# Next batch begun inside the last pair of heads, one transposition bank, and scores in 64-row tiles, in a four-layer transformer kernel

**Profiler page.** One profiled execution on the slowest core, in us unless ns is written; L12 is line 12 of the kernel. 1 busy time (PEld: TensorE's weight loads), 2 busy tenths in 40 slices (PEclk: granted clock), 3 DMA queues, 4 the chain that ended last, 5 costly groups with the idle time before them and its releaser, 6 DMA issues. The chain is left out here.

```text
span 2525.2 us, 45701 instructions
## 1 busy us (share of the span) xinstructions
PE 2377.4 (94%) x13516; PEld 1641.1 (65%) x13516; DVE 1752.0 (69%) x4418; ACT 1773.4 (70%) x3701; POOL 930.2 (37%) x806
## 2 busy tenths in 40 slices
PE   7999999998999999999999999989989999987998
PEld 3667666665666666665666666656666666656997
DVE  6768777676767676777767677767767776775124
ACT  5768777786867686877868686768768686844452
POOL 5434343433434344434334343425333443422000
PEclk8999999999999999999999999999999999998999
DMA  2000000001000000000000000000000000030000
GB/s 79 14 12 1 2 1 1 2 9 35 5 12 1 2 1 2 1 35 10 10 8 1 2 1 2 1 35 9 10 8 1 2 1 2 1 93 2 1 0 18
DMA packets 36409, 27.44 MB, mean 11 GB/s; under 512 B 10744, under 2 KB 32640, under 8 KB 35584
## 3 DMA queue, kind: packets, MB, share of 16 engines
q1 hardware_dynamic: 36096, 23.64, 3.4%
HBM read 22.59 MB, written 1.05 MB: 9 GB/s over the span
## 5 line engine op out<-in xcount | busy, mean ns | idle before, releaser
L738 DVE CUSTOM_DVE_ANT_0 prob<-bank,kr_bias 128x512 f32<-128x512 f32 x1024 | 693.7, 684 | 420.8 <-PE bank L922 413.8
L615 ACT ACTIVATE prob<-prob,neg_max 128x512 f32<-128x512 f32 x1024 | 738.1, 721 | 338.6 <-DVE neg_max L738 316.9
L526 POOL TENSOR_TENSOR k_lo<-k_sum,k_hi 64x512 fp32r<-64x512 f32 x512 | 654.7, 1279 | 533.4 <-DVE k_hi L731 503.3
L930 PE MATMUL bank<-ident,prob 128*128 128x128 f32 x4096 | 612.7, 273 | 20.8 <-DVE prob_t L745 18.9
L930 PEld LDWEIGHTS bank<-ident,prob 128*128 128x128 f32 x4096 | 499.5, 140 | 171.4 <-issue 28.7
L947 PE MATMUL bank<-prob_t,v_tok 128*64 128x512 f32 x2064 | 500.7, 609 | 0.8 <-DVE prob_t L745 0.8
L921 PE MATMUL bank<-k_hi,q_st 128*128 128x512 f32 x1024 | 481.2, 470 | 0.1
L922 PE MATMUL bank<-k_lo,q_st 128*128 128x512 f32 x1024 | 402.6, 393 | 0.0
L745 DVE COPY prob_t<-bank 128x512 f32<-128x512 f32 x512 | 351.2, 686 | 20.6 <-PE bank L930 20.6
L622 ACT ACTIVATE prob_t<-bank 128x512 f32<-128x512 f32 x512 | 300.1, 586 | 51.2 <-PE bank L930 48.4
L534 POOL COPY rec_wide<-rec 128x512 f32<-128x512 f32 x128 | 78.9, 616 | 631.7 <-DVE rec L751 631.7
(11 more groups left out here) (173 smaller groups left out, 2909.5 us busy)
## 6 DMA issues: line engine op xcount, KB each, us to landing
prob_t<-in_L_attn_W_qkv SPq DMA_DIRECT2D x4, 1024.0 KB, 4.9
o_w<-in_L_attn_W_o SPq DMA_DIRECT2D x5, 512.0 KB, 3.7
f_w<-in_L_attn_W_ff SPq DMA_DIRECT2D x10, 256.0 KB, 2.7
kr_feat<-in_L_attn_W_r SPq DMA_DIRECT2D x4, 512.0 KB, 3.2
prob_t<-in_L_attn_W_qkv SPq DMA_DIRECT2D x4, 512.0 KB, 5.9
kr_bias<-in_L_ffn_W SPq DMA_DIRECT2D x1, 2048.0 KB, 8.7
kr_bias<-in_L_ffn_W SPq DMA_DIRECT2D x4, 512.0 KB, 9.7
h_tok<-in_L_attn_x SPq DMA_DIRECT2D x4, 256.0 KB, 4.2
```

The costliest lines, as they stand in the source:

```text
L526: pool.tensor_tensor(k_lo[to, p % 2, a, :], k_sum[r, :], k_hi[r, p % 2, a, :].bitcast(F32), ALU.subtract)\
L615: act.activation(prob[:, j % N_PROB, :], prob[:, j % N_PROB, :], ACT.Exp, scale=-1.0, bias=neg_max[:, j % N_PROB:j % N_PROB + 1], accum_ou ...
L738: dve.tensor_tensor_reduce(prob[:, j % N_PROB, :], psS[j % 3][:], kr_bias[:, 2 * w + a, :], -SCALE, 3e38, ALU.add, ALU.min, neg_max[:, j % ...
L930: mm = pe.transpose(psT[j % 2][:, n * P:(n + 1) * P], prob[:, j % N_PROB, n * P:(n + 1) * P], ident[:])
```

**Timings so far.**

| what | value |
|---|---|
| median of 3 runs | 2535.68 us (2533.76 to 2541.27) |
| profiled execution, its own time | 2527.1 us |
| span of the profile | 2525.2 us |
| PE / VectorE / ScalarE / GpSimd busy | 94% / 69% / 70% / 37% |
| mean granted TensorE clock | 0.975 |
| one batch (1001.6 us to the last transposition before the next layer at 1131.5 us) | 130 us |
| busy in a stretch of 128 us inside one batch: PE, VectorE, ScalarE | 124.7, 96.5, 99.0 us |

**Reference program.**

```python
for i in range(L):                       # L = 4
    q, k, val = split(h @ W_qkv[i])      # b = 4, s = 512, H = 16, DH = 64
    kr = (r @ W_r[i]).reshape(s_len, H, DH)
    AC = einsum('bqhd,bkhd->bhqk', q + u, k)
    BD = einsum('bqhd,khd->bhqk', q + v, kr)
    prob = softmax((AC + BD) * inv_sqrt_d, axis=-1)
    vec = einsum('bhqk,bkhd->bqhd', prob, val).reshape(b, s_len, H * DH)
    h = layer_norm(h + vec @ W_o[i], ln1_g[i], ln1_b[i])
    ff = relu(h @ W_ff1[i] + b_ff1[i]) @ W_ff2[i] + b_ff2[i]
    h = layer_norm(ff, ln2_g[i], ln2_b[i])
```

**Modification.**

- The next batch's first projections, its first scores and its value projections are issued inside the last pair of heads of the batch before; only the first batch of a layer has a start of its own.
- Queries and keys of the two heads of a pair stay in their 64 rows. For two tiles (one of each head) there are three products of 64 rows each (high·high, high·low, low·high), in turn on the upper and lower rows and into two banks. The doubling of the keys on ScalarE is gone; the splits on ScalarE, VectorE and GpSimd work on 128 rows at once.
- There are four banks for scores and one for transpositions. Every turned tile goes into that one bank; VectorE copies tiles 0, 1, 4, 5 of a pair, ScalarE 2, 3, 6, 7.
- `prob_v` is in one piece after tile 5, in 16 matmuls of 256 columns instead of 8 of 512.
- Reciprocals are turned in 32x32 blocks on VectorE, written to memory by four DMAs, and read back, broadcast, by two.

```diff
...
-        q_st = sb("q_st", [P, 2, 2, S], F32R)
+        q_hi = sb("q_hi", [P, 2, S], F32R)
+        q_lo = sb("q_lo", [P, 2, S], F32R)
         k_sum = sb("k_sum", [P, S])
-        k_hi = sb("k_hi", [P, 2, 2, S], F32R)
-        k_lo = sb("k_lo", [P, 2, 2, S], F32R)
-        v_tok = sb("v_tok", [P, T, HP // 2 * P])
+        k_hi = sb("k_hi", [P, 2, S], F32R)
+        k_lo = sb("k_lo", [P, 2, S], F32R)
+        v_tok = sb("v_tok", [P, 2, T, HP // 2 * P])
         neg_max = sb("neg_max", [P, N_PROB])
         sums = sb("sums", [P, 2, 2 * T])
         v_col = sums[:, 0, :]
-        rec = sb("rec", [P, 2 * T])
-        rec_wide = sb("rec_wide", [P, T, 2, DH])
+        rec_t = sb("rec_t", [P, Q])
         rec_row = sb("rec_row", [P, S])
         prob = sb("prob", [P, N_PROB, S])
-        prob_t = sb("prob_t", [P, 2, 2, T, S])
+        prob_t = sb("prob_t", [P, 3, T, 2, P])
+        early_t = sb("early_t", [P, 2, T, 2, 2, P])
...
-        (psS0, psS1, psS2, psT0, psT1, psV, psA, psB) = bank
-        psS, psT = (psS0, psS1, psS2), (psT0, psT1)
-        bias_bank = (psS2, psT0)
+        (psS0, psS1, psS2, psS3, psT, psV, psA, psB) = bank
+        psS = (psS0, psS1, psS2, psS3)
+        bias_bank = (psS2, psT)
         halves = (slice(0, DH), slice(DH, P))
 
-        v_at = {(4, 5): (4,), (4, 6): (5, 6), (4, 7): (7,)}
-        v_bank = (psT0, psT1, psA, psS2, psA, psB, psA, psA)
-        ff1_at = {(2, 6): (0, 1), (3, 5): (2,), (3, 6): (3,)}
+        v_first = (psS2, psS3, psT, psB)
+        v_bank = (psA, psB, psA, psA, psA, psB, psA, psB)
+        v_at = {(0, 6): 4, (2, 2): 5, (2, 4): 6, (5, 2): 7}
+        v_next = {(6, 6): 0, (7, 2): 1, (7, 4): 2, (7, 6): 3}
+        ff_bank = (psB, psA, psA, psB)
+        ff1_at = {(3, 2): 0, (3, 4): 1, (3, 6): 2, (4, 2): 3}
+        MOVES, TURNS = (0, 1, 4, 5), (2, 3, 6, 7)
...
+                def spread_rec(w):
+
+                    sp.wait_ge(s_rect, rect_count)
+                    for a in range(4):
+                        sp.dma_start(rec_out[w % 2, :, a, :], rec_t[a * Q:a * Q + 2 * T, :]).then_inc(s_rsent, 16)
+                    sp.reg_add(rect_count, rect_count, 1)
+                    sp.wait_ge(s_rsent, rsent_count)
+                    for h, r in enumerate(halves):
+                        sp.dma_start(rec_row[r, :].rearrange("p (t q) -> p t q", t=T),
+                                     rec_out[w % 2].rearrange("(t h) a i -> h t (a i)", h=2)[h].unsqueeze(0)
+                                     .to_broadcast([DH, T, P])).then_inc(s_rrow, 16)
+                    sp.reg_add(rsent_count, rsent_count, 64)
...
-                    for a, r in enumerate(halves):
-                        act.activation(q_st[r, p % 2, a, :], psA[r, :], ACT.Identity,
-                                       bias=u_col[r, p:p + 1]).then_inc(s_qhi, 1)
-
-                def k_double(it, p):
-
-                    for a, r in enumerate(halves):
-                        act.wait_ge(s_khi, (it * HP + p) * 2 + a + 1)
-                        act.activation(k_hi[halves[1 - a], p % 2, a, :], k_hi[r, p % 2, a, :].bitcast(F32),
-                                       ACT.Copy).then_inc(s_kdup, 1)
+                    act.activation(q_hi[:, p % 2, :], psA[:], ACT.Identity, bias=u_col[:, p % HP:p % HP + 1])\
+                        .then_inc(s_qhi, 1)
...
-                def copy_even(it, j):
-                    w, a, t = j // 8, j % 8 // T, j % T
-                    act.wait_ge(s_T, it * NT + j + 1)
-                    act.activation(prob_t[:, w % 2, a, :, t * P:(t + 1) * P],
-                                   psT[0].rearrange("p (c q) -> p c q", c=T), ACT.Copy).then_inc(s_ca, 1)
+                def copy_turned(it, j):
+                    w, s = j // 8, j % 8
+                    act.wait_ge(s_T, it * NT + j + 2)
+                    act.activation(prob_t[:, 2 if s >= 4 else w % 2, :, s % 2, :],
+                                   psT.rearrange("p (c q) -> p c q", c=T), ACT.Copy).then_inc(s_ca, 1)
...
                 def least(it, j):
 
-                    w, a = j // 8, j % 8 // T
-
+                    w, a = j // 8, j % 2
+
+                    if j >= AHEAD:
+                        dve.wait_ge(s_T, it * NT + j - N_PROB + 2)
                     score_turns.wait()
-                    dve.tensor_tensor_reduce(prob[:, j % N_PROB, :], psS[j % 3][:],
-                                             kr_bias[:, 2 * w + a, :], -SCALE, 3e38, ALU.add, ALU.min,
+                    dve.tensor_tensor_reduce(prob[:, j % N_PROB, :], psS[j % N_SC][:],
+                                             kr_bias[:, 2 * (w % HP) + a, :], -SCALE, 3e38, ALU.add, ALU.min,
                                              neg_max[:, j % N_PROB:j % N_PROB + 1]).then_inc(s_max, 1)
 
-                def copy_odd(it, j):
-                    w, a, t = j // 8, j % 8 // T, j % T
-                    dve.wait_ge(s_T, it * NT + j + 1)
-                    dve.tensor_copy(prob_t[:, w % 2, a, :, t * P:(t + 1) * P],
-                                    psT[1].rearrange("p (c q) -> p c q", c=T)).then_inc(s_cv, 1)
+                def copy_early(it, j):
+                    w, t, h = j // 8, j % 8 // 4, j % 2
+                    dve.wait_ge(s_T, it * NT + j + 2)
+                    dve.tensor_copy(early_t[:, w % 2, :, h, t, :], psT.rearrange("p (c q) -> p c q", c=T))\
+                        .then_inc(s_cv, 1)
 
                 def reciprocals(it, p):
                     dve.wait_ge(s_exp, it * NT + 8 * p + 8)
-                    dve.wait_ge(s_wide, it * HP + p + 1)
-                    dve.reciprocal(rec[:], sums[:, p % 2, :]).then_inc(s_rec, 1)
+                    if p >= 1:
+                        dve.wait_ge(s_rect, it * HP + p)
+                    dve.reciprocal(rec, sums[:, p % 2, :]).then_inc(s_rec, 1)
+
+                def turn_rec(it, p):
+                    dve.wait_ge(s_rec, it * HP + p + 1)
+                    dve.transpose(rec_t[:], rec_and[:]).then_inc(s_rect, 1)
...
                 def scores(it, j):
-                    w, a, t = j // 8, j % 8 // T, j % T
-                    if j % T == 0:
-                        pe.wait_ge(s_qlo, (it * HP + w) * 2 + a + 1)
-                        pe.wait_ge(s_kdup, (it * HP + w) * 2 + a + 1)
-                        pe.wait_ge(s_klo, (it * HP + w) * 4 + 2 * a + 2)
-                    if j >= 3:
+
+                    w, t = j // 8, j % 8 // 2
+                    if t == 0:
+                        pe.wait_ge(s_qlo, it * HP + w + 1)
+                        pe.wait_ge(s_klo, it * HP + w + 1)
+                    if j >= N_SC:
                         pe.wait_ge(s_max, it * NT + j - 2)
-                    q = q_st[:, w % 2, a, t * P:(t + 1) * P]
-                    pe.matmul(psS[j % 3][:], q, k_hi[:, w % 2, a, :], start=True, stop=False)
-                    pe.matmul(psS[j % 3][:], q, k_lo[:, w % 2, a, :], start=False, stop=True)\
-                        .then_inc(s_S, 1)
+                    q = slice(t * P, (t + 1) * P)
+                    for i, (left, right) in enumerate(((q_hi, k_hi), (q_hi, k_lo), (q_lo, k_hi))):
+                        for a, r in enumerate(halves):
+                            mm = pe.matmul(psS[(j + a) % N_SC][:], left[r, w % 2, q], right[r, w % 2, :],
+                                           start=(i == 0), stop=(i == 2))
+                            if i == 2:
+                                mm.then_inc(s_S, 1)
 
                 def transposes(it, j):
+                    w, s = j // 8, j % 8
                     pe.wait_ge(s_exp, it * NT + j + 1)
-                    if j >= 2:
-                        pe.wait_ge((s_ca, s_cv)[j % 2], it * (NT // 2) + j // 2 + 1)
+                    if s in (0, 2, 4, 6):
+                        last, n = (s_cv, s // 4 * 2) if s in TURNS else (s_ca, s // 4 * 2)
+                        pe.wait_ge(last, it * NB + w * 4 + n + (s in TURNS) * 2 + 1)
+                    else:
+                        this, n = (s_ca, s // 4 * 2) if s in TURNS else (s_cv, s // 4 * 2)
+                        pe.wait_ge(this, it * NB + w * 4 + n + 2)
                     for n in range(T):
-                        mm = pe.transpose(psT[j % 2][:, n * P:(n + 1) * P],
+                        mm = pe.transpose(psT[:, n * P:(n + 1) * P],
                                           prob[:, j % N_PROB, n * P:(n + 1) * P], ident[:])
                     mm.then_inc(s_T, 1)
 
-                def prob_v(it, w, n):
+                def prob_v(it, w):
 
                     p = (w - 1) % HP
-                    if n == 0:
-                        pe.wait_ge(s_ca, it * (NT // 2) + 4 * w + 1)
-                        pe.wait_ge(s_cv, it * (NT // 2) + 4 * w + 1)
-
-                        if w == 1:
-                            pe.wait_ge(s_y1, it + 1)
-                        else:
-                            pe.wait_ge(s_attn, it * HP + w + 1)
-                    for a, r in enumerate(halves):
```

(234 more changed lines are left out.)

357 lines of the change are left out of this document (121 added, 236 removed).

**After the run.** Run time went up by 10.8%.

The changed kernel takes 2810.17 us (median of 4 runs, 2800.3 to 2813.62) beside 2534.72 us for the kernel before: a ratio of 1.108, 95% interval 1.104 to 1.111. It is slower by 275 us, where 80 us were forecast and 2730 us was the upper end of the range.

What follows compares the result with a forecast made beforehand. TensorE was taken to bound the kernel, at 134 us a batch in place of 130: +64 us for sixteen batches, 30 to 40 for layer starts, about 2,535 + 85 = 2,620; predicted 2,615 us, 8 in 10 between 2,500 and 2,730.

Steps and rivals of the forecast that it cites:

- the next tile can't be turned before the last is copied: One transposition bank: 0.60 us turning, about 0.14 each hand-off, 0.6 to 0.69 copy, near 1.55 us from tile to tile.
- each tile pays just this hand-over: TensorE has too little to put between turnings: 64 tiles make 99 us a batch; with work beyond slots, 134, not 130.
- will delay some copies: VectorE, busy 70% of the time, was said to delay some copies; no size given.
- 64-row tiles save a quarter of the scores' passes: Query-key products: if halves run side by side, two tiles take three passes, 0.7 us instead of nearly 1.
- The projections beyond their slots: Query projections, output projection (7.8 us) and second feed-forward on TensorE add about 9 us beyond their slots.
- The product with the values in one piece: Probability-value product, 3.8 us a pair of heads, between two turnings: exceeds its slot by 3.3 us, eight times: 26.
- The batch's start: The stall at a batch's start, mostly 3 to 6 us, 50 us in all, goes, as do the spreading transposes.
- The layer starts: Four layer starts with a filling pipeline, which the 130 us a batch had inside, add an estimated 30 to 40 us.
- The addition: Sixteen batches give +64 us, layer starts 30 to 40; the sum was written about 2,535 + 85 = 2,620 us.
- The reciprocals' way through memory hides: The reciprocals' trip through memory has a whole pair of heads, 15 us, and should hide.

**Why the prediction was right in its direction and too small in its size.**

**The main cause.** The change is slower because all turned tiles go through one bank. With that wait taken away (the copies read a constant buffer instead of the bank) the changed kernel took 2463.9 us instead of 2810.2; with one bank alone put into the kernel before, that took 2823.1 us instead of 2534.1. So 289 to 346 us hang on the bank, and all the rest of the change together gains 71 us at most, since without the wait VectorE's copies were shorter as well (0.46 us instead of 0.69).

**That the next tile can't be turned before the last is copied, about 1.55 us from tile to tile: right.** The steps from tile to tile that have nothing else to wait for were 1.41 to 1.57 us, made of 0.66 us for the turning, 0.57 to 0.69 for the copy and the hand-offs. It was even a little less than forecast.

**Where the sum failed: that each tile pays just this hand-over.** It was reckoned as a fixed 1.55 us a tile, with the work that does not fit between 134 us a batch. A batch took 148.6 us. The copy is not made when the tile is there but when its turn comes in its engine's order. At tile 2 of a pair it stood on ScalarE behind an exponential, which stood behind a least value, which stood behind the next keys on VectorE: 2.34 us for the step. The prediction said only that VectorE "will delay some copies" and gave it no term. With the copy put first the step fell to 1.43 us and the kernel to 2678.3 us, so this order alone was 132 us of the 275 (by the steps, 7 us of the 14.6 that a batch was longer than reckoned). In the kernel before, the copy came first in ScalarE's order, and there were two banks.

**That 64-row tiles save a quarter of the scores' passes: the mechanism right, the gain nil.** The prediction let two tiles of scores shrink from four passes, nearly 1 us, to three, 0.7 us. The halves did run side by side: line L972 of the profile's page has 1024 matmuls of 500 ns mean in 257.7 us busy. The Trainium skill, "TensorE: Matmul & The Clock Gate", section "Measured speedup vs the span model", gives a measured speed-up of 3.07 for four tiles of 32 rows; no run here has tiles of that shape. Here each block of three passes stands between transpositions of 128 rows, and the gaps on both sides grew by 0.18 and 0.09 us, a little more than the pass that was saved (0.23 us). From one transposition to the next over such a block it is 1.42 us with 64-row tiles and 1.36 with 128-row tiles, and with the bank wait gone the two kernels took 2463.9 and 2458.3 us. The missing gain changes little in the total, since most blocks of scores lie behind the bank's hand-over anyway: with 128-row tiles alone the changed kernel took 2782.7 us, 27.5 less, of which by an estimate 11 to 16 go with its higher clock.

**The projections beyond their slots, 9 us a batch: too small.** The query projection made its step 2.18 us, 0.73 over a plain one, 5.8 a batch; the pair with the output projection was 5.0 us longer than a plain pair and the one with the second feed-forward 1.9. Together that is 12.7 us. Other work between the tiles, for which the sum had no term, took 3 more.

**The product with the values in one piece, 3.3 us beyond its slot: about right.** The step took 5.08 us; over the 1.43 us of a plain step that is 3.65, 29 us a batch and not 26. The two halves of 256 columns are busy 513 us in all, where 512 columns were 501.

**The batch's start: cheaper, as forecast, but half of the stall stayed.** The distances from a batch's last tile to the next batch's first, 12 of them, fell from 207 us in all to 48, but the same work came back inside the last pairs, and the gain was eaten by the steps that are longer now. The prediction let the stall at the start, 50 us in 12 waits, go altogether. After, TensorE still stands 25.7 us in 8 waits. The end of a batch in the changed kernel, ScalarE's last instruction and the first ones of VectorE and TensorE after the stop:

```profile
830.29 0.58 ACT L640 ACTIVATE v_tok<-bank 128x512 f32<-128x512 f32 x1
832.46 0.69 DVE L776 CUSTOM_DVE_ANT_0 prob<-bank,kr_bias 128x512 f32<-128x512 f32 x1 [2.61 <-issue]
...
832.58 0.50 PE L972 MATMUL bank<-k_hi,q_hi 64*128 64x512 f32 x2 [2.98 <-issue]
```

They stand still together with nothing that the profile shows to wait for. In both kernels TensorE's stalls of 3 us and more at a batch's start stand exactly where it branches back to the start of its loop over the batches: 12 times before, with four passes a layer in the loop, and 8 times after, with three. At the other 4 starts, where the loop is left, the step is 1.5 us. The 8 steps were together 29 us longer than plain ones, for which the prediction had no term. That the branch is the reason fits these counts, but no run took it away. It costs TensorE less where no bank wait stands before it: without that wait the 8 steps were 2.4 to 2.8 us, and with 128-row tiles as well 1.4, a plain step, though VectorE still stood for 2.5 us at 7 of them.

**The layer starts, 30 to 40 us: about right.** From the start of a layer's last batch to the next layer's first it was 153.9 us before, 20.4 more than a plain batch, and is 178.8 in the median, 30.2 more: 10 us for each of these three layer changes. The very last batch grew by 14 us more than a plain one did, so it is about 40 us in all.

**The addition.** The terms of the sum, 64 us for 16 batches and 30 to 40 for the layer starts, make 94 to 104 us and not the 85 that were added. And the 130 us for a batch before leave out the stall before it; from start to start a batch took 133.5. With that figure the reckoned 134 would have given 8 us for 16 batches and not 64, further from the measured time still. So a part of what the forecast did reach was luck: one error made up for some of the missing terms.

**The reciprocals' way through memory hides: right.** The normalisation that reads them (L800) waited for their DMA once in 128 times, 5.8 us; the reads landed 3.0 us after their issue, with a pair of 17 us to do it in.

**The clock.** The mean granted clock was 0.961 against 0.975, about 90 us more at 1.2 GHz. Between executions of the changed kernel the time went from 2813.6 to 2800.3 us as the clock went from 0.961 to 0.973, so that by an estimate about 15 us of the 275 go with the clock. It was at its lower level after each of the 8 stops at the loop's branch; how much else of it comes from the waits for the bank was not isolated.

**What to carry to other kernels.**

A buffer that one engine fills and another empties is priced by the whole round trip, and the emptying starts when its turn comes in the other engine's queue: with one buffer every instruction ahead of the copy is on the path, so put the copy ahead of whatever waits for a third engine, or keep the second bank. Before a bank is taken for one purpose, count the tiles that go through the one it is taken from: here the second bank, missed at 1024 tiles, cost about 290 us or more, and the starts of 12 batches became 159 us shorter, of which a part came back as work inside the last pairs. And matmuls on the halves of the array must be counted from the last instruction of the other shape to the next one of it, not by their passes.

**What the runs showed of the hardware.**

- Two 64-row matmuls on the two halves of the array ran at the same time, but from 128-row transpositions to them and back it took 0.18 and 0.09 us longer than to and from 128-row matmuls, so a block of three such passes was no shorter (1.42 us from transposition to transposition) than one of four 128-row passes (1.36 us).
- A copy of 128x512 f32 into SBUF took VectorE 0.69 us out of a bank of PSUM and 0.46 us out of SBUF in the mean; ScalarE took 0.59 and 0.62 us.
- In the changed kernel TensorE (3.0 to 3.4 us) and VectorE (2.6 to 2.8 us) stopped together at each of the 8 branches back to the start of the loop over the batches, and at none of the 4 starts of a batch where the loop is left; after each of the 8 stops the granted clock was at its lower level (1.2 GHz) for some us. Without the bank wait and with 128-row tiles VectorE still stopped for 2.5 us at 7 of the 8, while TensorE's step there was a plain 1.4 us.
